# Four shared tiles in front of the routed ones instead of six, with the last pair's router work spread into the tiles

### What is the reference?

```python
# B=32, N=56 queries, M=1500 context rows, D=128, 16 heads of 64, 8 experts, hidden 352
x = x + xattn(layernorm(x), ctx)          # softmax(q k^T * 64**-0.5) v, then Wo and bo
h = layernorm(x).reshape(-1, 128)         # 1792 tokens
probs = softmax(h @ gate_w.T)
topw, topi = top_k(probs, 2); topw = topw / (topw.sum(-1, keepdims=True) + 1e-20)
ffn(h, g, u, d) = (silu(h @ g.T) * (h @ u.T)) @ d.T
out = x + ffn(h, shared) + sum over the two chosen experts of topw * ffn(h, expert)
```

### Which lines change?

- AHEAD is 4 instead of 6: four shared tiles stand in front, ten behind.
- The last pair's transposition, logits and ranks stand behind the gate and up products of tiles 4, 5 and 11 (before: at the end of tiles 2 and 3, and in tile 12). Its logits are copied to SBUF first, and the exponential follows in tile 6.
- Rows of the routed tiles are transposed two tiles ahead from tile 2 on; before, TensorE finished the pending shared work and turned rows 0 and 1 in one go ahead of tile 6.
- Pair 14's prob, rest and best lie in PSUM.
- Of the splits of x2 only the first chunk is made before the tiles; the others are made by GpSimd between the scatters of results (before, routed tiles 20 to 26).
- The last additions: group 3 is added by GpSimd; of group 2 GpSimd adds the two returned parts and VectorE makes one addition.

```diff
-AHEAD = 6
+AHEAD = 4
 NI = TQ + SL
 EARLY_PAIRS = PAIRS - 2
 FULL = -(-(2 * EARLY_PAIRS * PT - E * (P - 1)) // P)
-RANKS_AT = AHEAD + 6
-SCATTER_AT = 6
+TURN_AT, LOGITS_AT, RANKS_AT = 4, 5, 11
+SCATTER_AT = RANKS_AT + 2 - 2 - AHEAD
+X2_AT = {20: (1,), 22: (2,), 24: (3, 4), 26: (5,)}
...
+        def row_places(q):
+
+            if isinstance(q, int) and q == PAIRS - 2:
+                return psum_prob, psum_rest, psum_best
+            return prob[:], rest[:], best[:]
+
+        def logits_of(q):
+            if isinstance(q, int) and q == PAIRS - 1:
+                return logit_row[:]
+            return misc[0:PT, LGAT:LGAT + E]
...
-            for g, (t0, n) in enumerate(GROUPS):
+            for g in (0, 3, 1, 2):
+                t0, n = GROUPS[g]
                 for c in range(2):
...
-            for c in range(4):
-                if c in (0, 3):
-                    pool.wait_ge(t_ready, 3 * TILES * B)
-                x2_rest(c)
+            pool.wait_ge(t_ready, 3 * TILES * B)
+            x2_rest(0)
...
-            gu_rest(4)
-            d_rest(4)
             row_normalised(PAIRS - 1)
             second_row(PAIRS - 1)
-            for e in range(5, NE):
+            for e in range(4, NE):
                 gu_rest(e)
                 d_rest(e)
-            pool.wait_ge(x2T_kept, PAIRS - 1)
-            x2_round(4)
-            x2_rest(4)
             keep(PAIRS - 1)
-            pool.wait_ge(x2T_kept, PAIRS)
-            x2_round(5)
-            x2_rest(5)
             for r in range(SL):
...
+                for c in X2_AT.get(r, ()):
+                    pool.wait_ge(x2T_kept, (EARLY_PAIRS, PAIRS - 1, PAIRS)[max(0, c - 3)])
+                    x2_round(c)
+                    x2_rest(c)
...
-            for g in range(2):
+            for g in (0, 3, 1):
                 t0, n = GROUPS[g]
                 t = slice(t0, t0 + n)
                 pool.wait_ge(y_loaded[g], 32)
-                pool.wait_ge(y_done, last_of(t0 + n - 1) + 1)
+                pool.wait_ge(acc_loaded, 64)
+                if g < 2:
+                    pool.wait_ge(y_done, last_of(t0 + n - 1) + 1)
                 nc.gpsimd.tensor_tensor(acc_tok[:, t, :], acc_tok[:, t, :], y_back[:, 0, t, :], ALU.add).then_inc(pool_added, 1)
-                pool.wait_ge(pool_added, g + 1)
+                pool.wait_ge(pool_added, (1, 3, 0, 2)[g])
                 nc.gpsimd.tensor_tensor(acc_tok[:, t, :], acc_tok[:, t, :], y_back[:, 1, t, :], ALU.add).then_inc(both_added[g], 1)
+            t0, n = GROUPS[2]
+            t = slice(t0, t0 + n)
+            pool.wait_ge(y_loaded[2], 32)
+            nc.gpsimd.tensor_tensor(y_back[:, 0, t, :], y_back[:, 0, t, :], y_back[:, 1, t, :], ALU.add).then_inc(y_summed, 1)
...
             expert = {}
             for i in range(NI + 2):
                 if i == AHEAD:
-                    turn_h(i - 1)
-                    down(i - 2, None)
-                    pe.wait_ge(exp2_done, PAIRS)
-                    turn_row(0)
-                    turn_row(1)
                     expert[0] = expert_of(0)
                 if i == 0:
                     ranks(PAIRS - 2)
@@ -914,23 +924,30 @@
                     gate_up(i, expert.get(routed(i)))
                     if routed(i) is not None and routed(i) < SL - 1:
                         expert[routed(i) + 1] = expert_of(routed(i) + 1)
+                if i in (TURN_AT, LOGITS_AT, RANKS_AT):
+                    pe.wait_ge(xl_done, i - AHEAD + 2)
+                if i == TURN_AT:
+                    turn_x2(PAIRS - 1)
+                if i == LOGITS_AT:
+                    logits(PAIRS - 1)
                 if i == RANKS_AT:
-                    pe.wait_ge(xl_done, i - AHEAD + 2)
                     ranks(PAIRS - 1)
                 if i == 0:
                     output(PAIRS - 1)
-                if 0 < i <= NI and i != AHEAD:
+                if 0 < i <= NI:
                     turn_h(i - 1)
-                if i > 1 and i != AHEAD:
+                if i > 1:
                     down(i - 2, expert.get(routed(i - 2)))
-                if i == 2:
-                    turn_x2(PAIRS - 1)
-                if i == 3:
-                    logits(PAIRS - 1)
+                if i == AHEAD - 2:
+                    pe.wait_ge(x1_ready, PAIRS)
+                if i == TURN_AT:
+                    pe.wait_ge(x2T_copied, PAIRS)
+                if i == LOGITS_AT:
+                    pe.wait_ge(logit_kept, 1)
                 if i == RANKS_AT:
                     pe.wait_ge(counted, PAIRS)
-                if routed(i) is not None and routed(i) < SL - 2:
-                    turn_row(routed(i) + 2)
+                if 0 <= i + 2 - AHEAD < SL:
+                    turn_row(i + 2 - AHEAD)
...
-                    for c in range(4):
-                        x2_round(c)
+                    x2_round(0)
...
-                nc.scalar.activation(prob[:], r_exp[:], ACT.Copy, scale=r_rec[:, 0:1]).then_inc(prob_ready, 1)
+                nc.scalar.activation(row_places(q)[0], r_exp[:], ACT.Copy, scale=r_rec[:, 0:1]).then_inc(prob_ready, 1)
...
-                if i == AHEAD:
-                    round_x(0)
-                    round_x(1)
...
-                if routed(i) is not None and routed(i) < SL - 2:
-                    round_x(routed(i) + 2)
+                if i == TURN_AT:
+                    x2_columns(PAIRS - 1)
+                if 0 <= i + 2 - AHEAD < SL:
+                    round_x(i + 2 - AHEAD)
+                if i == LOGITS_AT + 1:
+                    exponential2(PAIRS - 1)
+                if i == LOGITS_AT + 2:
+                    probabilities(PAIRS - 1)
+                if i == 0:
+                    d_round(3)
+                    d_round(4)
+                    d_round(5)
+                if i == 1:
+                    d_round(6)
+                    gu_round(8)
+                if i == 2:
+                    d_round(7)
                 if i == 3:
-                    x2_columns(PAIRS - 1)
-                if i == 4:
-                    exponential2(PAIRS - 1)
-                if i == 5:
-                    probabilities(PAIRS - 1)
-                if i == 1:
-                    d_round(4)
-                if i in (0, 2, 3, 4, 5):
-                    d_round((3, 0, 5, 6, 7, 8)[i])
-                if i == 1:
-                    gu_round(8)
-
+                    d_round(8)
...
+                if beyond(k) and n == 2:
                     sum_inverse(PAIRS - 2)
-                if beyond(k) and n == 2:
...
+            def keep_logits(q):
+                dve.wait_ge(logit_made, q + 1)
+                nc.vector.tensor_copy(logit_row[:], misc[0:PT, LGAT:LGAT + E]).then_inc(logit_kept, 1)
...
-                nc.vector.scalar_tensor_tensor(out=best[:], in0=prob[:], scalar=tops[:, 0:1], in1=prefer[:],
+                prob, _, best = row_places(q)
+                nc.vector.scalar_tensor_tensor(out=best, in0=prob, scalar=tops[:, 0:1], in1=prefer[:],
...
-            def add_back(g):
-
-                t0, n = GROUPS[g]
-                t = slice(t0, t0 + n)
-                dve.wait_ge(y_loaded[g], 32)
-                dve.wait_ge(y_done, last_of(11 if g == 2 else 12) + 1)
-                nc.vector.tensor_tensor(acc_tok[:, t, :], acc_tok[:, t, :], y_back[:, 0, t, :], ALU.add).then_inc(first_added, 1)
-                dve.wait_ge(first_added, g - 1)
-                nc.vector.tensor_tensor(acc_tok[:, t, :], acc_tok[:, t, :], y_back[:, 1, t, :], ALU.add).then_inc(both_added[g], 1)
...
-                if i == 4:
+                if i == LOGITS_AT:
+                    keep_logits(q)
                     shift(q)
-                if i == 5:
+                if i == LOGITS_AT + 2:
                     sum_inverse(q)
-                if i == RANKS_AT - 4:
+                if i == RANKS_AT - 3:
                     highest(q)
-                if i == RANKS_AT - 3:
                     first_tied(q)
-                    first_place(q)
                 if i == RANKS_AT - 2:
+                    first_chosen(q)
                     others(q)
-                    second(q)
                 if i == RANKS_AT - 1:
+                    second_tied(q)
                     second_place(q)
-                    both_chosen(q)
                 if i == RANKS_AT:
...
-                if i in (NI - 1, NI):
-                    add_back(i - NI + 3)
+                if 0 <= i + 2 - AHEAD < SL:
+                    rest_x(i + 2 - AHEAD)
+                if i == NI:
+                    t0, n = GROUPS[2]
+                    t = slice(t0, t0 + n)
+                    dve.wait_ge(y_summed, 1)
+                    dve.wait_ge(y_done, last_of(t0 + n - 1) + 1)
+                    nc.vector.tensor_tensor(acc_tok[:, t, :], acc_tok[:, t, :], y_back[:, 0, t, :], ALU.add).then_inc(both_added[2], 1)
```

(64 more changed lines are left out.)

### What did one profiled run look like?

The page is one execution under the profiler, slowest core; times in us unless marked ns, Lnnn a source line. Parts: engine busy times, 40 slices in busy tenths (PEclk is TensorE's granted clock), DMA queues, the critical chain, the costliest instruction groups (busy, mean ns, idle before and its releaser), DMA issues.

```text
span 1509.6 us, 31417 instructions
## 1 busy us (share of the span) xinstructions
PE 1479.4 (98%) x8994; PEld 1334.1 (88%) x8994; DVE 1127.4 (75%) x2772; ACT 963.1 (64%) x2417; POOL 1017.6 (67%) x1166
## 2 busy tenths in 40 slices
PE   8999999999999999999999999999999999997898
PEld 6889999898989899998989898898989898896898
DVE  5777777778687777778776877777786877876677
ACT  4666666656666666656566666657666666666565
POOL 4666676758576777758586767767586767757543
PEclk9999999999999999999999999999999999999899
DMA  7555111011011111111101111101100111104123
GB/s 154 97 98 98 57 42 37 32 44 42 28 41 41 47 41 36 36 39 44 37 30 41 47 41 47 41 23 44 44 30 34 47 41 47 42 23 154 30 66 101
DMA packets 62290, 77.79 MB, mean 52 GB/s; under 512 B 19424, under 2 KB 50384, under 8 KB 62240
## 3 DMA queue, kind: packets, MB, share of 16 engines
q1 hardware_dynamic: 60096, 73.01, 17.2%
q0 software_dynamic: 2144, 4.16, 0.9%
HBM read 63.24 MB, written 13.91 MB: 51 GB/s over the span
## 4 chain that ended last, share of the span: by engine, by line
PE 94%; DVE 2%; POOL 1%; ACT 1%; issue 1%; DMA 0%; SPq 0%; POOLq 0%; DVEq 0%; ACTq 0%
PE turned L723 19%; PE Ups L706 10%; PE S L685 10%; PE Ups L708 10%; PE Ups L707 10%; PE S L687 10%; PE S L686 10%; PE misc L738 3%; PE misc L750 3%; PE Ups L886 1%; PE turned L865 1%; PE S L855 1%; PE S L857 1%; PE S L856 1%; PE Ups L887 1%
## 5 line engine op out<-in xcount | busy, mean ns | idle before, releaser
L1005 ACT ACTIVATE probs<-S,small 128x500 f32<-128x500 f32 x672 | 450.6, 675 | 432.1 <-DVE small L1193 432.1
L619 POOL TENSOR_SCALAR probs<-probs,small 128x500 f32<-128x500 f32 x672 | 449.7, 687 | 364.8 <-DVE small L1178 347.3
L1166 DVE TENSOR_TENSOR pT_lo<-turned,pT_hi 125x512 fp32r<-125x512 f32 x672 | 450.4, 684 | 203.0 <-ACT pT_hi L1019 202.2
L1189 DVE TENSOR_REDUCE small<-S 128x1 f32<-128x500 f32 x672 | 450.6, 676 | 108.8 <-PE S L687 106.4
L1019 ACT ACTIVATE pT_hi<-turned 125x512 fp32r<-125x512 f32 x672 | 377.1, 602 | 42.1 <-PE turned L723 37.2
L723 PEld LDWEIGHTS turned<-ident,probs 128*125 128x125 f32 x2688 | 327.3, 187 | 14.8 <-issue 1.7
L723 PE MATMUL turned<-ident,probs 128*125 128x128 f32 x2688 | 332.0, 273 | 2.5 <-DVE pT_lo L1166 1.4
L706 PE MATMUL Ups<-pT_hi,ctx_hi 125*128 125x512 f32 (+1 forms) x768 | 283.1, 369 | 3.6 <-DVE U L1121 2.7
L685 PE MATMUL S<-ctxT_hi,A_hi 128*128 128x500 f32 x672 | 280.4, 417 | 2.1 <-POOL A_lo L445 1.7
L708 PE MATMUL Ups<-pT_hi,ctx_lo 125*128 125x512 f32 (+1 forms) x768 | 279.9, 364 | 0.0
L707 PE MATMUL Ups<-pT_lo,ctx_hi 125*128 125x512 f32 (+1 forms) x768 | 278.5, 363 | 0.0
(11 more groups left out here) (211 smaller groups left out, 1525.4 us busy)
## 6 DMA issues: line engine op xcount, KB each, us to landing
raw<-ctxT SPq DMA_DIRECT2D x32, 750.0 KB
raw<-ctx SPq DMA_DIRECT2D x32, 750.0 KB
x_by_rank<-template SPq DMA_DIRECT2D x14, 516.0 KB, 8.9
gu_raw<-guT SPq DMA_DIRECT2D x9, 352.0 KB, 5.6
xs<-x_by_rank SPq DMA_DIRECT2D x35, 65.0 KB, 1.8
d_raw<-dT SPq DMA_DIRECT2D x9, 192.0 KB, 5.9
y_back<-y_by_choice SPq DMA_DIRECT2D x6, 256.0 KB, 4.2
x_res<-x_tok SPq DMA_DIRECT2D x16, 56.0 KB, 7.0
```

The costliest lines, as they stand in the source:

```text
L619: nc.gpsimd.tensor_scalar(pr[:, c], pr[:, c], rec_sum[:, n % 2:n % 2 + 1], 1.0, ALU.mult, ALU.mult).then_inc(norm_done, 1)
L1005: nc.scalar.activation(probs[n % 2][:, t * THIRD:t * THIRD + THIRD], S[:, t, 0:THIRD], ACT.Exp, bias=neg_max[:, n % 2:n % 2 + 1], accum_ou ...
L1166: nc.vector.tensor_tensor(pT_lo[half][:, c, r], turned[q][0:KP, :, :], pT_hi[half][:, c, r].bitcast(F32), ALU.subtract).then_inc(lo_done, 1)
L1189: nc.vector.tensor_reduce(part_max[:, t:t + 1], S[:, t, 0:THIRD], AX.X, ALU.max).then_inc(pmax_done, 1)
```

### How long did it take before?

| | |
|---|---|
| time, median of 3 runs | 1513.14 us (1512.64 to 1514.04) |
| profiled execution, its own time | 1511.55 us |
| its span in the profile | 1509.6 us |
| TensorE (PE) busy | 1479.4 us, 98% |
| VectorE (DVE) busy | 1127.4 us, 75% |
| ScalarE (ACT) busy | 963.1 us, 64% |
| GpSimd (POOL) busy | 1017.6 us, 67% |
| chain that ended last | PE 94% |

### What did the forecast say?

TensorE, 98% busy, was taken to bound the kernel nearly everywhere. About 7 us less idle time, 3 us from the clock and about 1 us at the end made 11 us together, for 1502 us, range 1497 to 1508.

### Faster or slower?

Change in run time: -0.64%.

| | before | changed |
|---|---|---|
| executions of the first comparison | 1512.64 to 1514.04 us, median 1513.39 | 1503.64 and 1504.64 us |
| ratio, with its 95% interval | | 0.9936 (0.9919 to 0.9952) |
| the same compared again, on another chip | 1513.2 us median | 1503.12 us median of five, ratio 0.9931 (0.9917 to 0.9944) |
| profiled execution, its own time | 1511.55 us | 1504.64 us |
| its span | 1509.6 us | 1502.8 us |

The kernel became faster by 9 to 10 us. Two of the changed kernel's first four executions took 7962.82 and 8407.68 us (which makes the median of the four 4733.73 us); none of the five later ones did, nor any of 24 executions of six near copies. No trace shows such an execution, it stays unexplained, and all that follows leaves the two out.

What follows compares the result with a forecast made beforehand.

Steps and rivals of the forecast that it cites:

- The row's wait, 3.6 us: Where attention ends and tiles begin: TensorE's 3.6 us wait for the last pair's normalised row, expected nearly all gone.
- The wait for U, from 2.7 to about 1 us: Before the last attention products: 2.7 us falls to about 1, as ScalarE loses three of four roundings ahead.
- The wait for pair 14's choice, 1.0 us: Router's choice of pair 14: the 1.0 us wait goes, the 5.87 us VectorE operation becoming short on PSUM operands.
- The drained start, about 2 us: Start of the routed tiles: turning two rows, rounding and subtracting, about 2 us, becomes part of the pipeline.
- The price of 1 to 2 us for that wait: Routed rows are wanted two tiles sooner, so a new wait for their load costs 1 to 2 us.
- The table change on ScalarE stays: Between tiles: the exponential still makes ScalarE change its table twice, so the 2.4 us wait for hid stays.
- The clock gives back 3 us: Where attention meets the tiles: matmuls run less at the lower clock, for a gain of 3 us.
- the 4 to 5 us that the low clock was said to cost before: Between 1380 and 1420 us before: about 4 to 5 us lost as matmuls run slower after the two gaps.
- The end, about 1 us: Last additions: group 2 takes one of 0.69 us instead of two, group 3 leaves VectorE; about 1 us gained.
- that nothing would be paid in the routed tiles: Routed tiles: the sum charged them no cost beyond the 1 to 2 us wait for the rows' load.
- the sum of 11 us: Whole kernel: about 7 us of idle time, 3 us of clock and about 1 us at the end.

### Why was the prediction right, and where it was not?

The time was forecast at 1502 us, range 1497 to 1508; the kernel took 1504.14 us (mean of its two usable executions) and, on another chip, 1503.12.

**Main cause of the outcome.** 9 to 10 us were won where attention hands over to the feed-forward tiles. From 1360 to 1420 us TensorE idled 13.5 us before (busy 46.5 of 60) and 6.2 after (53.8 of 60). About 5 to 8 us came between tiles 1 and 8 (28.74 us before, 23.57 and 20.89 in two profiles after), and the largest wait that went there is that for the row of the last pair: it is turned two tiles later and normalised one expert earlier, so TensorE's 3.6 us wait for it is gone. With just this put back the same 3.6 us wait returned, the first routed row was turned 3.1 us later, and the kernel took 1507.08 us, a ratio to the kernel before of 0.9946 against 0.9931 for the change. That is a loss of about 2 us and not 3.6, because the new wait for the routed row's load went away in return; the intervals of the two ratios overlap, and what shows the cause is the wait in the trace. Another 3.1 us were won ahead of tile 0 (16.64 to 13.5 us), where the waits for U and for pair 14's choice went from 2.7 and 1.0 us to 0.9 and nothing.

**The row's wait, 3.6 us, nearly all gone: right.** What remains at that place is the wait for the routed row's load, 1.3 to 1.4 us.

**The wait for U, from 2.7 to about 1 us: right**, it is 0.9. With the three other splits of x2 in front again it was 2.2 us and 1.25 us of the 3.1 were lost. Even so the way from pair 14's turning to the last attention products was 8.14 us, against 8.71 before; the only other edit there is the reciprocal, which now stands behind the copy of U. In the trace before, VectorE stood 0.43 us for the exponential's sum ahead of this reciprocal, and the copy of U came behind both. So the 0.6 us are put down to it by the trace, not by a run.

**The wait for pair 14's choice, 1.0 us, gone because of PSUM: the gain was right, its reason was not needed.** With the three tensors in SBUF again, TensorE reached tile 0 just as soon (13.55 us against 13.52). There the operations took 0.34 to 0.94 us each and got in between GpSimd's subtractions, though these follow each other without a gap. PSUM was enough too: with the subtractions back and PSUM kept, the operation took 0.23 us. So in one profile each, either part alone went without the wait. That fewer subtractions on GpSimd suffice is not safe, though: in the profile with the subtractions back another small operation with its operands in SBUF, the weights into xw, was held for 3.65 us through the same four subtractions. TensorE did not wait for that one.

**The drained start, about 2 us: over-sized as a gain of its own.** With the drain put back the kernel took 1505.02 us, a ratio of 0.9936: its 1.7 us of waits return (1.5 in the kernel before), but the load wait of 1.4 us vanishes because the rows are wanted later. The price of 1 to 2 us for that wait was right; the two terms nearly cancel.

**The table change on ScalarE stays: right, but its wait did not stay at 2.4 us.** ScalarE still loads a table twice, 1.28 us each, around the exponential. TensorE's wait for hid fell to 1.4 us, a gain that the sum did not have. In the kernel before a rounding of weights of 0.52 us stood between the two loads and in the changed one nothing does; what the other 0.5 us are was not tested.

**The clock gives back 3 us: wrong as a fixed term.** Between tiles 1 and 8 TensorE was busy for 20.0 us before, and for 19.6 and 17.0 us in two profiles of the changed kernel. So the clock gave back 0.4 us in one (granted 0.91 from 1380 to 1420 us) and 3.0 in the other (1.00), with idle time within 0.1 us of each other, 4.0 and 3.9. The 3 us are about the most it could give, since in the second profile the clock never fell there; the 4 to 5 us that the low clock was said to cost before were too much. On the second chip the granted clock of whole executions was 0.991 to 0.994 in nine of the kernel before and 0.996 to 0.999 in five of the changed one.

**The end, about 1 us: right**, 0.9 us (5.39 to 4.49 us from the last transposition to the last addition, and 5.37 with the old additions). GpSimd's share of them has little room left: its list ended together with the last store in one profile and 0.7 us ahead of it in the other, and with six tiles in front 2.4 us after it.

**The step that failed: that nothing would be paid in the routed tiles.** The sum had no term for them. Splitting x2 between GpSimd's scatters delays the scatters (3.9 us apart instead of 2.1), these delay the loads, and five tiles take 11.4 instead of 10.44 us. With three of the five moved splits in front again they take 10.44. So moving them wins 1.25 us ahead of the tiles and gives 1.0 back; that is part of why the sum of 11 us came out 1 to 2 us too large; in the profile with the low clock the other part is the clock.

How much the load wait, the low clock and the drain were worth together in the kernel before is open: they were not put back at once. So are the two executions near 8 ms.

On the 5.87 us operation of the kernel before, the Trainium skill bears directly ("SBUF — State Buffer", section "Who interferes with whom"): a VectorE instruction with two SBUF inputs contends with a GpSimd instruction that reads SBUF, and one with at most one SBUF input does not, as long as it is outside the 2-port perf modes. The traces agree for the operations with two tensors: 0.23 us with one of them in PSUM, 0.68 to 0.87 us with both in SBUF beside GpSimd's subtractions. Operations with a single tensor in SBUF and a per-row scalar were held as well, for 0.68, 0.94 and, in one copy, 3.65 us; in which mode they ran, no trace here says.

### What carries over to other kernels?

Where two engines' stages meet, undo the parts of a change one at a time: here, by one profile each, two of its parts went without the same wait singly, and a third only traded a drain for a load wait. Work moved off a crowded stretch lands somewhere; before calling that place free, look for the chain behind the engine that gets it (here scatter, buffer, load, turning), not at its busy share. That holds for the end as well: an engine off the critical path can still be the last to finish. And compare distances between marks in the trace, not positions: over 1,360 us of unchanged work two profiles of one kernel were already 1.6 us apart.

### What did the runs show of the hardware?

- The same program with the same waits (1.3 and 1.4 us) once kept TensorE at 2.4 GHz and once saw it fall to 1.2 GHz, with 2.7 us between the two. The Trainium skill ("TensorE: Matmul & The Clock Gate", Part 1) says that the number of matmuls at the lower clock differs from run to run at a kernel's start; here the same is seen in its middle.
- A small VectorE operation on SBUF was held for 5.87 us while GpSimd ran a row of operations, the last of which ended at 1380.73 us, 0.02 before it. In the copy with the choice in SBUF, similar operations were held for at most 0.94 us beside subtractions of 0.92 us each. In the copy with the splits in front, an operation of 112x2 elements that began at 1377.58 us, 0.05 after the first of these four subtractions, was held for 3.65 us until all four were done. What decides whether one gets in between two of them, no run here shows.
- The drain at the end of GpSimd's list ended 5.57 to 5.58 us after GpSimd's last addition in all nine traces. It is not counted as busy time, and in the copy with six shared tiles in front it set the end of the program, 2.4 us after the last store had landed.
- Two of nine executions of the changed kernel took 5.3 and 5.6 times its usual time.
